# Graph attention on one core: the input rows of chunks 3 to 7 ordered by GpSimd in place of SP and ScalarE

## The chip, the cores and the metric

The kernel runs on one core of one Trainium2 chip. The metric is the device time in microseconds of one execution; lower is better. The engines are named PE (TensorE), DVE (VectorE), ACT (ScalarE), POOL (GpSimd) and SP (SyncE).

## What is computed

```python
def reference(x, adj, W, a):            # x 8192x128 f32, adj 8192x8192 int32, W 128x128, a 256x1
    h = jnp.maximum(_layernorm(x, axis=-1), 0.0)
    Wh = h @ W
    s1 = Wh @ a[:128, 0]
    s2 = Wh @ a[128:, 0]
    e = leaky_relu(s1[:, None] + s2[None, :], 0.2)
    attention = softmax(where(adj > 0, e, -9e15), axis=1)
    return x + elu(attention @ Wh)
```

## The kernel before

The 8192 rows are cut into 8 chunks of 1024 (8 tiles of 128 rows), and the output rows into 8 bands of 1024. Each chunk of x is normalised, turned, multiplied with W and kept in SBUF as `wh`. For each band and each of 64 tiles of 128 source rows, DVE makes one weight tile of 128x1024 (`weigh`, L762) out of the band's row factors, the source's column factors and the adjacency gate, and PE multiplies it with `wh` into PSUM (`multiply`, L1056): 8 matmuls a tile. The first band is different: it is worked off while the chunks are still being prepared, and its first chunk goes in two halves (`weigh_half` L750, `weigh_other_half` L756; `multiply_half` L1079).

The adjacency comes in units of 2 MB (4 loads of 512 KB, called `raw`, `load_unit`, L196), two units to a chunk and band. SP orders the loads of partition groups 0 and 1, ACT those of groups 2 and 3. ACT makes gate bytes of a unit (L455), DVE turns them (L738). Unit 0 is special: ACT makes one half of its gates (L488), DVE the other (`second_words`, L743), and both wait for all four of its loads.

The rows of x (tile `xs`) come by `load_x` (L187), four loads of 128 KB to a chunk, one for each partition group. Chunks 0 to 2 are loaded at the start, groups 0 and 1 by SP, 2 and 3 by ACT. For chunks 3 to 7 a table says behind which adjacency unit they are ordered:

```python
ROWS_BEHIND = {0: 3, 2: 4, 4: 5, 6: 6, 8: 7}
```

The statistics of a chunk are made by DVE (`statistics`, L633), which waits for all four loads of the chunk. For chunks 2 and up the inverse standard deviation is made by POOL (`late_variances(n)`). It has two parts: a head of six small operations (L318 to L323) that signals `late_ready`, and then, after DVE has made a first guess (`seeds(n)`, L659 and L660, which waits for `late_ready`), fourteen small operations that refine it (L329 to L334). POOL then normalises chunk 2 (`normalise(2, 0)`, `normalise(2, 1)`, L305 and L306), ACT the later chunks (L409).

Every engine works off its own instructions in the order of the program. POOL's order is: the halves of chunks 0 and 1 that it normalises, `late_variances(2)`, chunk 2's normalising, and then `late_variances(3)` to `late_variances(7)`. DVE's order from unit 0 on is: L743, four L695/L697, `seeds(2)`, the first turn, `weigh_half` 0 to 7 with `statistics(3)` between them, `weigh_other_half` 0 and 1, `seeds(3)`, `weigh_other_half` 2 to 7, and then chunk 1's `weigh` with `seeds(4)` behind its first tile.

Of the kernel before, what the change touches and what calls it, by code (L numbers as in the profile page):

```python
# [31 lines left out]
RAW_SLOTS = 4  # L32
# [6 lines left out]
def graph_attention(nc, x, adj, w, a, out):  # L39
# [3 lines left out]
    CHUNKS = N // CHUNK  # L43
# [7 lines left out]
    GATHER = QUAD  # L51
    EARLY = 2
    AHEAD = 2

    ROWS_BEHIND = {0: 3, 2: 4, 4: 5, 6: 6, 8: 7}
    NORM = float(F) ** 0.5
    assert F == P and BANDS % 2 == 0 and BANDS == CHUNKS and UNITS % RAW_SLOTS == 0 and STEPS % WT_SLOTS == 0
    assert STEPS == 2 * GROUP and TILES == WB * QUAD
# [3 lines left out]
    with ExitStack() as ctx:  # L62
# [122 lines left out]
        def load_x(eng, k, group):  # L185
            part = slice(group * SQ, (group + 1) * SQ)
            eng.dma_start(xs[part, k * STEPS:(k + 1) * STEPS, :].rearrange("p (w b) f -> p w (b f)", b=QUAD),  # L187
                          x_runs[group, k]).then_inc(x_in[k], 16)
# [21 lines left out]

        @block.sync
        def _(sp):
            def load_rows(k, groups):
                for group in groups:
                    load_x(sp, k, group)

            sp.dma_start(wext[:, 0:F], w).then_inc(w_in, 16)
            for group in (0, 1):
                load_x(sp, 0, group)
            for k in range(2):  # L220
                sp.dma_start(a21[:, 1 - k:2 - k], a[k * F:(k + 1) * F, :]).then_inc(a_in, 16)
            for k in range(1, EARLY + 1):
                for group in (0, 1):
                    load_x(sp, k, group)
            for u in range(RAW_SLOTS):
                load_unit(sp, 0, u, (0, 1))
                if u in ROWS_BEHIND:
                    load_rows(ROWS_BEHIND[u], (0, 1))

            def safe_path():  # L230
                def band_of_loads(band, half, rows=True):
                    for u in range(UNITS):
                        sp.wait_ge(gate_ready, band * UNITS + (u - RAW_SLOTS + 1))
                        load_unit(sp, band, u, (0, 1))
                        if u == UNITS - 4 and rows:

                            sp.wait_ge(r_stored, 16)
                            sp.wait_ge(weights_ready, band * BAND_STEPS + 1)
                            sp.dma_start(rbc[:, 1 - half, :], r_runs[bass.ds(band + 1, 1), :].to_broadcast([P, BAND]))\
                                .then_inc(r_in, 16)  # L240
                        if u == UNITS - 1:
                            sp.wait_ge(out_ready, band)
                            store_band(sp, band - 1, range(4), out_done)

                for u in range(RAW_SLOTS, UNITS):
                    sp.wait_ge(gate_ready, u - RAW_SLOTS + 1)
                    load_unit(sp, 0, u, (0, 1))
                    if u in ROWS_BEHIND:
                        load_rows(ROWS_BEHIND[u], (0, 1))
                band_of_loads(1, 1)  # L250
                with sp.Fori(1, BANDS // 2 - 1) as pair:
                    for half in range(2):
                        band_of_loads(pair * 2 + half, half)
                band_of_loads(BANDS - 2, 0)
                band_of_loads(BANDS - 1, 1, rows=False)
                for h in range(2):
                    sp.wait_ge(last_ready, h + 1)
                    for group in (0, 1):
                        part = slice(group * SQ, (group + 1) * SQ)
                        sp.dma_start(out_runs[group][:, BANDS - 1, h, :], obuf[part, h * UNIT:(h + 1) * UNIT])\  # L260
                            .then_inc(out_done, 16)
                sp.wait_ge(out_done, (BANDS - 1) * 64 + 128)

            def general_path():
                for k in range(EARLY + 1 + RAW_SLOTS // 2, CHUNKS):
                    load_rows(k, range(4))
                for k in range(RAW_SLOTS):
                    sp.wait_ge(raw_in[k], 64)
                with sp.Fori(0, BANDS) as k:
                    for t in range(TILES):  # L270
                        sp.wait_ge(g_adj_free, k * TILES + (t + 1))
                        for group in range(4):
                            sp.dma_start(adj_rows[group * SQ:(group + 1) * SQ, :],
                                         adj_tiles[group, t // QUAD, t % QUAD][:, bass.ds(k, 1), :]
                                         .rearrange("y k j -> y (k j)")).then_inc(g_adj, 16)

            with sp.If(safe(sp)):
                safe_path()
                sp.nop()
            with sp.Else():  # L280
                general_path()
                sp.nop()
            sp.nop()

        @block.gpsimd
        def _(pool):
# [14 lines left out]
            def normalise(n, odd):  # L301
                row = [P, GROUP, F]
                t = slice((2 * n + odd) * GROUP, (2 * n + odd + 1) * GROUP)
                to = xn[n % 2][:, odd * GROUP:(odd + 1) * GROUP, :]
                link(nc.gpsimd.tensor_tensor(to, xs[:, t, :], mean[:, t].unsqueeze(2).to_broadcast(row), ALU.subtract))  # L305
                nc.gpsimd.tensor_tensor(to, to, scale[:, t].unsqueeze(2).to_broadcast(row), ALU.mult).then_inc(xn_pool, 1)  # L306

            pool.wait_ge(norm_ready, 1)
            normalise(0, 1)
            pool.wait_ge(norm_ready, 2)  # L310
            normalise(1, 0)
            normalise(1, 1)

            def late_variances(n):
                pool.wait_ge(stats_done, 2 * n + 2)
# [24 lines left out]
            pool.wait_ge(xt_ready, 2)  # L340
            normalise(EARLY, 0)
            normalise(EARLY, 1)
            for n in range(EARLY + 1, CHUNKS):
                late_variances(n)
            base = links[0]

            def general_path():
# [48 lines left out]
        def _(act):  # L396
# [41 lines left out]
            act.wait_ge(norms_done, 1)  # L438
            nc.scalar.activation(bound[:, :], ps[:, 1, 0:2], ACT.Sqrt, scale=float(F)).then_inc(bound_ready, 1)
            normalise(0, 0)  # L440
            for group in (2, 3):
                load_x(act, 3, group)
            load_unit(act, 0, 1, (2, 3))
            deviations(1)
            relu(0)
# [3 lines left out]
            def safe_path():  # L449
# [43 lines left out]
                def load_ahead(u):  # L493

                    ahead = u + AHEAD
                    if ahead >= RAW_SLOTS:
                        act.wait_ge(gate_ready, ahead - RAW_SLOTS + 1)
                    load_unit(act, ahead // UNITS, ahead % UNITS, (2, 3))
                    load_rows(ahead)

                def load_rows(u):
                    if u in ROWS_BEHIND:
                        for group in (2, 3):
                            load_x(act, ROWS_BEHIND[u], group)

                def first_band():
                    source_factors(0)
                    source_factors(1)
                    first_words()
                    load_rows(2)  # L510
                    exp_rows(0)
                    relu(2)
                    relu(3)
# [71 lines left out]

            def general_path():
                load_unit(act, 0, 3, (2, 3))
                for group in (2, 3):
                    load_x(act, 4, group)
                for n in range(1, CHUNKS):  # L590
                    if n > EARLY:
                        normalise(n, 0)
# [633 lines left out]
```

## Time and profile before

| | us |
|---|---|
| median of 3 runs (978.61 to 980.67) | 979.72 |
| the profiled execution, its time | 979.24 |
| its span, first to last instruction | 977.6 |
| PE busy | 949.5 |
| DVE busy | 845.0 |
| ACT busy | 528.9 |
| POOL busy | 60.0 |

The page of the profile gives busy times over the whole span. PE is near its whole span, and POOL only works in the first 105 us. What the start-up costs is read from the chain of waits and from the timeline of the first 60 us. Instructions that issue DMAs are not counted as busy; the timeline shows them for SP and ACT as SPq and ACTq, with the time for which the issue held the queue.

### The profile page before, as it was taken

To read this page: it belongs to the slowest core of one execution; us is meant where nothing else is said; L and a number is where in the kernel's file an instruction comes from. 1 tells how busy PE (TensorE), PEld (TensorE's weight loads), DVE (VectorE), ACT (ScalarE), POOL (GpSimd) and SP (SyncE) were. 2 spreads that over 40 slices of the span, in tenths; PEclk is the share of its full clock that TensorE was granted. 3 is DMA by queue.
4 is the path that set the end of the run, shared out by engine and by line. 5 is a ranking of instruction groups with operands and counts; after the bars stand their busy time and mean duration, and the time that the engine had idled before them with its cause. 6 is when DMAs were issued, how large, how long until landed. Compare 5 with 4: busy or idle time off the path is not lost.

```text
span 977.6 us, 21311 instructions
## 1 busy us (share of the span) xinstructions
PE 949.5 (97%) x8432; PEld 945.6 (97%) x8432; DVE 845.0 (86%) x841; ACT 528.9 (54%) x358; POOL 60.0 (6%) x140
## 2 busy tenths in 40 slices
PE   3899999999999999999999999999999999999996
PEld 3899999999999999999999999999999999999995
DVE  5999889898889988898888988889888988889885
ACT  3788654665456545465446554564554654465520
POOL 3764200000000000000000000000000000000000
PEclk8999999999999999999999999999999999999998
DMA  9999999999999999999999999999999999999700
GB/s 270 324 345 340 310 249 296 330 279 355 327 300 264 313 333 303 292 265 333 326 294 279 288 354 297 289 267 312 331 313 264 286 341 316 285 287 286 221 0 24
DMA packets 276945, 280.73 MB, mean 287 GB/s; under 512 B 9696, under 2 KB 272032, under 8 KB 276896
## 3 DMA queue, kind: packets, MB, share of 16 engines
q1 hardware_dynamic: 140176, 143.48, 53.2%
q10 hardware_dynamic: 136720, 136.63, 50.2%
q8 instruction: 27, 0.44, 0.2%
q14 instruction: 22, 0.18, 0.1%
HBM read 275.84 MB, written 4.23 MB: 286 GB/s over the span
## 4 chain that ended last, share of the span: by engine, by line
PE 94%; DVE 2%; DMA 1%; POOL 1%; SPq 0%; issue 0%; POOLq 0%
PE ps L1056 92%; DMA raw<-in_adj 1%; PE ps L1028 1%; PE ps L1018 0%; PE ps L1065 0%; DVE weights L756 0%; POOL big L305 0%; SPq L187 0%; DVE big L738 0%; POOL big L306 0%; DVE wh L695 0%; DVE big L881 0%; DVE stats L633 0%; POOL root L331 0%; DVE big L892 0%
## 5 line engine op out<-in xcount | busy, mean ns | idle before, releaser
L1056 PE MATMUL ps<-wh,weights 128*128 (+1 forms) x8064 | 905.0, 275 | 1.1 <-DVE weights L762 1.1
L1056 PEld LDWEIGHTS ps<-wh,weights 128*128 128x128 f32 x8064 | 903.1, 192 | 1.8 <-issue 1.2
L762 DVE SCALAR_TENSOR_TENSOR weights<-big,beta 128x1024 f32<-128x1024 f32 x504 | 636.2, 1274 | 108.5 <-PE ps L1056 106.9
L455 ACT ACTIVATE gate<-raw 128x4096 uint8<-128x4096 int32 x127 | 460.2, 3624 | 360.3 <-DVE big L738 324.0
L738 DVE STREAM_TRANSPOSE big<-gate 128x1024 int32<-128x1024 int32 x128 | 158.5, 1238 | 0.0
L482 ACT ACTIVATE big<-ps,rden 128x128 f32<-128x128 f32 x56 | 23.1, 412 | 14.8 <-issue 14.8
L483 ACT ACTIVATE big<-ps,rden 128x128 f32<-128x128 f32 x56 | 23.4, 418 | 0.0
L578 ACT ACTIVATE big<-big 128x512 f32<-128x512 f32 x2 | 1.3, 630 | 33.7 <-DVE big L881 33.7
L1079 PE MATMUL ps<-wh,weights 128*128 128x129 f32 x128 | 16.7, 280 | 2.1 <-DVE weights L756 1.2
L1079 PEld LDWEIGHTS ps<-wh,weights 128*128 128x128 f32 x128 | 15.1, 191 | 3.4 <-DVE weights L756 2.2
L1028 PE MATMUL ps<-wext,big 128*128 128x130 f32 x128 | 16.5, 282 | 0.4 <-issue 0.4
L1028 PEld LDWEIGHTS ps<-wext,big 128*128 128x128 f32 x128 | 15.6, 198 | 0.8 <-issue 0.8
L633 DVE BATCH_NORM_STATS2 stats<-xs 128x6 f32<-128x128 f32 x64 | 13.6, 279 | 2.0 <-DMA xs<-in_x 1.7
L417 ACT ACTIVATE big<-ps 128x512 f32<-128x512 f32 x16 | 9.5, 592 | 5.1 <-PE ps L1018 4.9
L428 ACT ACTIVATE wh<-ps,bias 128x4 f32<-128x4 f32 x16 | 4.2, 264 | 13.6 <-PE ps L1028 13.3
L695 DVE TENSOR_TENSOR wh<-ps,wh 128x512 f32<-128x512 f32 x16 | 10.8, 676 | 0.2
L409 ACT ACTIVATE obuf<-xs,shift,scale 128x128 f32<-128x128 f32 x24 | 9.5, 484 | 0.0
L799 DVE TENSOR_TENSOR big<-big 128x1024 f32<-128x1024 f32 x7 | 8.5, 1219 | 0.0
L804 DVE TENSOR_TENSOR obuf<-big,xs 128x1024 f32<-128x1024 f32 x7 | 8.5, 1218 | 0.0
L330 POOL TENSOR_TENSOR root<-root,late_var 128x8 f32<-128x8 f32 x18 | 8.4, 467 | 1.4
L409 ACT ACTIVATE big<-xs,shift,scale 128x128 f32<-128x128 f32 x20 | 8.0, 484 | 0.0
L1040 PE MATMUL ps<-identf,zcol 128*128 128x128 f32 x16 | 3.0, 349 | 4.8 <-DVE zcol L702 4.8
(96 smaller groups left out, 141.3 us busy)
## 6 DMA issues: line engine op xcount, KB each, us to landing
raw<-in_adj ACTq DMA_DIRECT2D x256, 512.0 KB, 11.1
raw<-in_adj SPq DMA_DIRECT2D x256, 512.0 KB, 11.2
out_x<-obuf SPq DMA_DIRECT2D x28, 128.0 KB, 10.6
big<-r_rows SPq DMA_DIRECT2D x6, 512.0 KB, 13.6
xs<-in_x ACTq DMA_DIRECT2D x16, 128.0 KB, 9.7
xs<-in_x SPq DMA_DIRECT2D x16, 128.0 KB, 9.7
out_x<-obuf SPq DMA_DIRECT2D x4, 64.0 KB, 1.7
out_x<-obuf ACTq DMA_DIRECT2D x4, 64.0 KB, 2.0
```

Of the source, the lines that this page charges most:

```text
L409: ins = nc.scalar.activation(xn[n % 2][:, odd * GROUP + u, :], xs[:, t, :], ACT.Identity, bias=shift[:, t:t + 1], scale=scale[:, t:t + 1])
L417: nc.scalar.activation(ht[:, g % 2, :], ps[:, xt_bank(g), :], ACT.Relu, scale=NORM, accum_out=hsum[:, g:g + 1]).then_inc(ht_ready, 1)
L455: nc.scalar.activation(gate[:, u % GATE_SLOTS, :, :], raw[:, u % RAW_SLOTS, :, :], ACT.Sign)\
L482: nc.scalar.activation(hbuf[:, rows], columns, ACT.Copy, scale=by)
L483: ins = nc.scalar.activation(ebuf[:, rows], columns, ACT.Exp, scale=by)
L633: ins = nc.vector.bn_stats(stats[:, t, :], xs[:, t, :])
L695: nc.vector.tensor_tensor(to[:, :, :, 0:F], source[:, :, :, 0:F], to[:, :, :, F:FD].to_broadcast([P, 2, 2, F]), ALU.mult)
L738: return nc.vector.transpose(turned[:, chunk, :, half * UNIT:(half + 1) * UNIT], words)
L762: nc.vector.scalar_tensor_tensor(weights[:, v % WT_SLOTS, :], rbc[:, half, :], beta[:, bass.ds(jt, 1)], turned_bytes[:, chunk, v // QUAD, ...
L1028: ins = nc.tensor.matmul(product_banks(g)[:, u // 2, u % 2 * FE:(u % 2 + 1) * FE], ht[:, g % 2, u * P:(u + 1) * P], wext[:, :], start=True ...
L1056: ins = nc.tensor.matmul(acc[half][:, t // BANK_TILES, t % BANK_TILES, 0:FD], weights[:, u % WT_SLOTS, t * P:(t + 1) * P], moving, start=s ...
L1079: ins = nc.tensor.matmul(acc[0][:, t // BANK_TILES, t % BANK_TILES, 0:FD], weights[:, v % WT_SLOTS, t * P:(t + 1) * P], wh[:, v, 0:FD], st ...
```

## The change

The table `ROWS_BEHIND` and all loads of chunks 3 to 7 by SP and ACT go. POOL orders all four loads of these chunks: chunks 3 and 4 between its normalising of chunk 1 and `late_variances(2)`, chunk 5 between its normalising of chunk 2 and `late_variances(3)`, chunk 6 behind `late_variances(3)`, chunk 7 behind `late_variances(4)`. Sizes, partitions, semaphores and what waits for them stay the same: twenty loads of 128 KB.

```diff
-    ROWS_BEHIND = {0: 3, 2: 4, 4: 5, 6: 6, 8: 7}
...
         @block.sync
...
             for u in range(RAW_SLOTS):
                 load_unit(sp, 0, u, (0, 1))
-                if u in ROWS_BEHIND:
-                    load_rows(ROWS_BEHIND[u], (0, 1))
...
         @block.gpsimd
...
+            def load_rows(k):
+                for group in range(4):
+                    load_x(pool, k, group)
+
             pool.wait_ge(norm_ready, 1)
             normalise(0, 1)
             pool.wait_ge(norm_ready, 2)
             normalise(1, 0)
             normalise(1, 1)
+            load_rows(3)
+            load_rows(4)
...
             pool.wait_ge(xt_ready, 2)
             normalise(EARLY, 0)
             normalise(EARLY, 1)
+            load_rows(5)
             for n in range(EARLY + 1, CHUNKS):
                 late_variances(n)
+                if n + 3 < CHUNKS:
+                    load_rows(n + 3)
...
         @block.scalar
...
             normalise(0, 0)
-            for group in (2, 3):
-                load_x(act, 3, group)
             load_unit(act, 0, 1, (2, 3))
...
                     load_unit(act, ahead // UNITS, ahead % UNITS, (2, 3))
-                    load_rows(ahead)
...
                     first_words()
-                    load_rows(2)
                     exp_rows(0)
```

POOL's queue at the end of its work on chunk 1, before the change (`obuf` holds the normalised rows of chunk 1; `late_dif` to `late_var` are the head of `late_variances(2)`):

```order
L306 TENSOR_TENSOR obuf<-obuf,scale 128x512
L318 TENSOR_TENSOR late_dif<-stats 128x8
L319 TENSOR_TENSOR late_var<-stats 128x8
L320 TENSOR_TENSOR late_total<-stats 128x8
L321 TENSOR_TENSOR late_dif<-late_dif 128x8
```

And of the changed kernel at the same place (its line numbers are lower by 12 from the top of POOL's program, by 6 behind its `load_rows`):

```order
L294 TENSOR_TENSOR obuf<-obuf,scale 128x512
L185 DMA xs<-in_x 32x2x512 x8
L312 TENSOR_TENSOR late_dif<-stats 128x8
L313 TENSOR_TENSOR late_var<-stats 128x8
L314 TENSOR_TENSOR late_total<-stats 128x8
```

Eight DMA issues now stand between the normalising of chunk 1 and the head of `late_variances(2)`.

POOL's queue at the end of its normalising of chunk 2, whose rows lie in `big`, before the change:

```order
L306 TENSOR_TENSOR big<-big,scale 128x512
L305 TENSOR_TENSOR big<-xs,mean 128x512
L306 TENSOR_TENSOR big<-big,scale 128x512
L318 TENSOR_TENSOR late_dif<-stats 128x8
L319 TENSOR_TENSOR late_var<-stats 128x8
```

And with the change:

```order
L294 TENSOR_TENSOR big<-big,scale 128x512
L293 TENSOR_TENSOR big<-xs,mean 128x512
L294 TENSOR_TENSOR big<-big,scale 128x512
L185 DMA xs<-in_x 32x2x512 x4
L312 TENSOR_TENSOR late_dif<-stats 128x8
```

Four issues stand ahead of the head of `late_variances(3)`; four more each stand ahead of those of `late_variances(4)` and `late_variances(5)`.

SP's queue at the start, before the change:

```order
L187 DMA xs<-in_x 32x2x512 x4
L196 DMA raw<-in_adj 32x16x256 x2
L187 DMA xs<-in_x 32x2x512 x2
L196 DMA raw<-in_adj 32x16x256 x4
L187 DMA xs<-in_x 32x2x512 x2
L196 DMA raw<-in_adj 32x16x256 x2
L207 TENSOR_LOAD flag
```

And with the change:

```order
L185 DMA xs<-in_x 32x2x512 x4
L194 DMA raw<-in_adj 32x16x256 x8
L205 TENSOR_LOAD flag
L205 ISA x2
L265 COMPARE_AND_BRANCH
```

The adjacency loads now follow one another without rows between them.

## Rows read from the trace of the kernel before

**Rows 1.** The page: the chain that ended last, by engine.

```profile
PE 94%; DVE 2%; DMA 1%; POOL 1%; SPq 0%; issue 0%; POOLq 0%
```

**Rows 2.** The chain that ended last: start, length (us), what.

```profile
6.01 14.08 DMA raw<-in_adj
...
37.55 0.18 DVE seed L659
...
48.79 2.02 PE ps L1056 x16
```

**Rows 3.** Timeline of DVE: start, length (us), instruction, [idle before <- releaser].

```profile
20.11 1.23 DVE L743 TENSOR_SCALAR gate<-raw 128x2048 uint8<-128x2048 int32 x1 [4.98 <-DMA raw<-in_adj]
...
22.84 0.16 DVE L659 TENSOR_SCALAR seed<-late_var 128x8 int32<-128x8 int32 x1
...
26.04 0.87 DVE L633 BATCH_NORM_STATS2 stats<-xs 128x6 f32<-128x128 f32 x4
...
34.40 2.04 DVE L756 SCALAR_TENSOR_TENSOR weights<-big,beta 128x512 f32<-128x512 f32 x2
37.55 0.17 DVE L659 TENSOR_SCALAR seed<-late_var 128x8 int32<-128x8 int32 x1 [1.11 <-POOL late_var L323]
...
48.56 0.16 DVE L659 TENSOR_SCALAR seed<-late_var 128x8 int32<-128x8 int32 x1
...
48.84 1.28 DVE L762 SCALAR_TENSOR_TENSOR weights<-big,beta 128x1024 f32<-128x1024 f32 x1
...
64.73 0.17 DVE L659 TENSOR_SCALAR seed<-late_var 128x8 int32<-128x8 int32 x1
```

**Rows 4.** Timeline of POOL around the head of `late_variances(2)`.

```profile
17.70 0.21 POOL L318 TENSOR_TENSOR late_dif<-stats 128x8 f32<-128x8 f32 x1
...
18.88 0.20 POOL L323 TENSOR_TENSOR late_var<-late_var,late_dif 128x8 f32<-128x8 f32 x1
23.29 0.20 POOL L329 TENSOR_TENSOR root<-seed 128x8 f32<-128x8 f32 x1 [4.21 <-DVE seed L660]
```

**Rows 5.** Timeline of POOL around the heads of `late_variances(3)` to `late_variances(5)`.

```profile
35.19 0.66 POOL L318 TENSOR_TENSOR late_dif<-stats 128x8 f32<-128x8 f32 x1
35.81 0.69 POOL L319 TENSOR_TENSOR late_var<-stats 128x8 f32<-128x8 f32 x1
...
37.32 0.20 POOL L323 TENSOR_TENSOR late_var<-late_var,late_dif 128x8 f32<-128x8 f32 x1
...
43.65 0.23 POOL L334 TENSOR_SCALAR shift<-root 128x8 f32<-128x8 f32 x1
45.60 0.64 POOL L318 TENSOR_TENSOR late_dif<-stats 128x8 f32<-128x8 f32 x1 [1.72 <-DVE stats L633]
...
47.21 0.20 POOL L323 TENSOR_TENSOR late_var<-late_var,late_dif 128x8 f32<-128x8 f32 x1
...
57.80 1.17 POOL L318 TENSOR_TENSOR late_dif<-stats 128x8 f32<-128x8 f32 x1 [1.96 <-DVE stats L633]
...
60.98 0.20 POOL L323 TENSOR_TENSOR late_var<-late_var,late_dif 128x8 f32<-128x8 f32 x1
```

**Rows 6.** Timeline of PE in chunk 1 of the first band.

```profile
51.09 3.74 PE L1056 MATMUL ps<-wh,weights 128*128 128x129 f32 x32
```

**Rows 7.** Timeline of SP's DMA issues: start, length (us) of so many issues.

```profile
1.32 0.89 SPq L187 DMA_DIRECT2D xs<-in_x  x2
...
17.91 5.97 SPq L187 DMA_DIRECT2D xs<-in_x  x2
```

**Rows 8.** Tile xs: instructions, duration in ns (min/median/max), first and last start.

```profile
L187 ACTq DMA_DIRECT2D xs<-in_x x16: 317/446/1476, 0.9 to 64.3; - x16
...
L305 POOL TENSOR_TENSOR big<-xs,mean x3: 1038/1387/1486, 9.8 to 32.6; 128x512 f32<-128x512 f32 x3
```

**Rows 9.** DMA issues by line: count, KB each, median us from issue to landing.

```profile
xs<-in_x SPq DMA_DIRECT2D x16, 128.0 KB, 9.7
```

**Rows 10.** A stretch of 2 us: engines' busy us, PE's granted clock, DMA share, GB/s.

```profile
20.00:22.00 2.00, 0.35 (x2) 0.35 (x3) 1.90 (x4) 1.90 (x1) 0.00 (x0) 0.50 1.10 344
```

More of the change, by code:

```diff
@@ L212, in _ @@
         def _(sp):
-            def load_rows(k, groups):
-                for group in groups:
-                    load_x(sp, k, group)
             sp.dma_start(wext[:, 0:F], w).then_inc(w_in, 16)
@@ L247, in safe_path @@
                     load_unit(sp, 0, u, (0, 1))
-                    if u in ROWS_BEHIND:
-                        load_rows(ROWS_BEHIND[u], (0, 1))
                 band_of_loads(1, 1)
@@ L264, in general_path @@
             def general_path():
-                for k in range(EARLY + 1 + RAW_SLOTS // 2, CHUNKS):
-                    load_rows(k, range(4))
                 for k in range(RAW_SLOTS):
@@ L498, in load_ahead @@
                     load_unit(act, ahead // UNITS, ahead % UNITS, (2, 3))
-                    load_rows(ahead)
[L501 to L504, printed above, removed]
                 def first_band():
@@ L587, in general_path @@
                 load_unit(act, 0, 3, (2, 3))
-                for group in (2, 3):
-                    load_x(act, 4, group)
                 for n in range(1, CHUNKS):
```

## The prediction

> **What bounds the kernel now.** I first read the page's chain that ended last: 94% of it is PE [rows 1], so an edit that takes no work from PE can only move the time where PE does not yet run through. That is the start-up. The same chain in order of time shows what stands there [rows 2]: the last load of adjacency unit 0 is ordered at 6.01 and lands 14.08 us later, at 20.09; the chain then crosses DVE, POOL, and at 37.55 a first guess by DVE for chunk 3; from 48.79 on its pieces are PE's. Whatever delays the chain between 20 and 49 us delays the end one to one.
>
> The timelines then show the two strands that run there. DVE waits for unit 0 (4.98 us idle before 20.11), and reaches the guess for chunk 2 at 22.84 [rows 3]. POOL has made the head of chunk 2's variances long before: it runs from 17.70 to 19.08, and POOL then sits idle for 4.21 us until that guess [rows 4]. From 23.29 POOL works without a pause to the end of the head of chunk 3 at 37.52 [rows 5], and there DVE waits for it: 1.11 us of idle time before its guess at 37.55, released by POOL [rows 3]. So POOL has 3.76 us to spare before the guess for chunk 2 (22.84 less 19.08), and none between there and the guess for chunk 3. Both places are where the change puts DMA issues.
>
> **What the change removes.** Twenty issues leave SP and ACT. SP takes 0.45 us for one when its queue is short (0.89 for two) and 2.99 when its queue is long (5.97 for two) [rows 7]; ACT 0.32 to 1.48 [rows 8]. None of them is in front of the chain: SP's rows of chunk 3 stand behind its loads of unit 0, and ACT's behind its own. I count them at nothing; the 4.98 us wait of DVE for unit 0 [rows 3] covers ACT's. What remains is that the four loads of chunk 3 (4 x 128 KB [rows 9], 0.52 MB) no longer take DMA time beside the end of unit 0. At the 344 GB/s of that stretch [rows 10] all of it is worth 1.5 us, if unit 0 were delayed by each byte; it is worth nothing if unit 1 moves up into the same place, which it does, since the loads of unit 1 are next in both queues. Range for this term: minus 1.5 to 0. It counts only if POOL is not late by then, since DVE runs into the wait for POOL behind unit 0.
>
> **What it adds to POOL.** Let c be the time for which one issue holds POOL. No row of before has a DMA issue on POOL, so I bound c. From below: even a POOL operation on 8 elements takes 0.20 us [rows 4], and SP's quickest issue 0.45 [rows 7]. From above: the longest POOL operation here is 1.49 us [rows 8]. One load is 64 rows of 2 KB; if POOL makes their descriptors itself, in a loop over them, it is nearest to a POOL operation that loops over data, 1.04 us undisturbed [rows 8]. I take c = 1.04, with 0.45 and 1.49 as ends, and 0.20 as the extreme.
>
> The Trainium skill ("DMA: Bandwidth & Descriptors", section "Latency and other measured facts") gives about 1 us to the first byte on this path and blames the emission by GpSimd's cores; by it as c the sum below would be 7.5 us. No row here shows it.
>
> The terms:
> - Chunks 3 and 4, eight issues ahead of the head of chunk 2. The head ends 8c later and DVE does not need it before 22.84: 8c - 3.76 = 8.32 - 3.76 = **4.56**. Behind DVE's guess stand its first turn and all of `weigh_half`, so PE starves as well.
> - Chunk 5, four issues ahead of the head of chunk 3, with no slack: 4c = 4.16. Something comes back. This head took 2.33 us before (35.19 to 37.52) as its first two operations took 0.66 and 0.69 [rows 5], beside DVE's two-input operations that ran from 34.40 to 36.44 [rows 3]. The head of chunk 2, with DVE idle, took 1.38 [rows 4]. With the head moved behind 36.44, DVE is already idle: 0.95 less. Net **3.21**.
> - Chunk 6, four issues ahead of the head of chunk 4. POOL idled 1.72 us there [rows 5], and the head ended at 47.41, 1.15 before DVE's guess at 48.56 [rows 3]. Behind that guess the next weight tile ends at 50.12 [rows 3], and PE takes it at 51.09 [rows 6]: 0.97 more. 4.16 - 1.72 - 1.15 - 0.97 = **0.32**.
> - Chunk 7, four issues ahead of the head of chunk 5: POOL idled 1.96 there and was done 3.55 before DVE's guess (61.18 to 64.73) [rows 3, 5]. 5.51 covers 4.16: **0**.
>
> Sum 8.1 us. On the profiled execution's own 979.24 (a span of 977.6 and 1.6 around it) that gives **987.3**; against the median of 979.72 it lies half a us higher, so I say 987.5.
>
> Costs that I set at nothing, and their cover. *Rows that land later*: the fourth load of chunk 3 is now ordered at 17.70 + 4.16 = 21.9 and DVE reads it at 26.04 + 4.56 = 30.6. It has 8.7 us; the median to landing before was 9.7 [rows 9], behind adjacency loads in the same queue. Were it 9.7 again, DVE would be 1.0 late, hidden by its wait at the guess for chunk 3 (1.11 and term two). *PE's clock*: in 20 to 22 us, after PE had idled for want of unit 0, the granted clock was 0.50 [rows 10], the lower of the two levels (1.2 GHz). Term one and two each make PE idle for 3 to 5 us more, so it may fall again; up to 2 us, which the longer waits for POOL mostly hide. Both stay in the range.
>
> **A rule against it.** DMA share is 1.10 at 20 to 22 us [rows 10], so the engines that move bytes are full already and a third queue only divides them. The Trainium skill says the same ("DMA: Bandwidth & Descriptors", section "Issuing engines are not separate DMA queues"): ordering from several engines saves the issue time alone. By it no gain is to be had from bandwidth, as in my sum; the trace agrees with the full share.
>
> **The rivals.**
> - *The issue is cheap* (c at most 0.45, like SP's short queue). Term one is 3.6 - 3.76, nothing; term two 1.8 - 0.95 = 0.85; the rest is covered. 980.1 to 980.6: no change. For it: SP and ACT do it in 0.32 to 0.45 [rows 7, 8]. Against it: those are other engines, and POOL's small operations, 0.20 us each for 8 elements [rows 4], are slow ones. The loss passes 0.2% of the time, 1.96 us, where 12c - 4.71 = 1.96, at c = 0.56. 22%.
> - *Faster*: POOL passes its issues on without being held (c near 0.1), and unit 0 lands earlier by the whole 1.5 us of term "removed" or more, since the rows no longer share DMA time with it. 979.24 - 1.5 = 977.7, just short of 0.2%; it decides only if the chunk 2 head is also done by 21 us. Nothing in the profile speaks for c below 0.2. 4%.
> - *DVE holds POOL during the issues.* L743 makes 2048 elements in 1.23 us [rows 3], 0.60 ns each, against 1.02 / 512 = 2.0 ns for L756 (waits included) [rows 3]; it runs at 20.11, in the middle of POOL's eight issues. POOL's operations were held by DVE's at 35.19 and 35.81 [rows 5]. If L743 holds the issues for its whole length, term one grows by 1.23: 988.5 on the profiled scale. The Trainium skill has such a lock ("SBUF — State Buffer", section "A bandwidth-pool intuition that's wrong (but worth ruling out)"): a queue fed by GpSimd waits until a DVE copy ends. By that rule the time is that 988.5; no row here shows an issue in this state. 15%, inside the likeliest range.
> - *The queue fills*: an issue on POOL takes what SP's took with a long queue, 2.99 [rows 7]: 8 x 2.99 - 3.76 + 4 x 2.99 - 0.95 + 4 x 2.99 - 3.84 = 39.3 us, 1018. Against it: SP took 0.45 at first, with its own queue short [rows 7], and POOL's queue carries only rows. 4%.
>
> **How the numbers follow.** The likeliest case is c between 0.56 and 1.49, with or without the lock: 55% and 15%, together 70%, and its own range is 981.2 (1.96 above 979.24) to 995.8: at c = 1.49 the terms are 8.16, 5.01 and 2.12, 15.3, and with the lock 16.5. The cheap issue has 22%, faster 4%, the full queue 4%. The range of 80% starts in the cheap case, at 980.2, and ends at 996. A change under 0.2% can't be told from none by a measurement of this kernel. Faster 0.04, same 0.22, slower 0.74.
>
> **What will show it.** In the changed kernel's timeline POOL should have a gap of about 8.3 us between its second L306 of chunk 1 and the head of chunk 2, with issues in it, and one of about 4.2 ahead of the head of chunk 3. DVE should wait about 4.6 us for POOL ahead of its first guess, and about 4.3 ahead of its second (1.11 and 3.21). PE's unbroken work should start at about 57 instead of 48.79, and from there the distance to the end should be the same to within 1 us. The forecast is wrong if the head of chunk 2 still ends by 22.8, or if DVE waits behind 25 us for rows of x and not for POOL.

## The result and the profile after

The change makes the kernel slower: 984.48 us median of 6 runs (983.39 to 984.76) against 980.19 (978.61 to 981.77) for the kernel before on the same chip, a ratio of 1.0043, 95% interval 1.0033 to 1.0053. That is 4.3 us where 8.1 were forecast. The profiled execution took 984.26 us with a span of 982.6, 5.0 more than before.

The page of the changed kernel, from its busy times, its queues, its chain that ended last, its groups and its DMA issues:

```profile
PE 952.9 (97%) x8432; PEld 948.8 (97%) x8432; DVE 844.2 (86%) x841; ACT 529.0 (54%) x358; POOL 71.9 (7%) x160
...
q1 hardware_dynamic: 139376, 142.17, 52.4%
q10 hardware_dynamic: 135920, 135.32, 49.3%
q0 software_dynamic: 960, 2.62, 1.0%
...
PE 91%; DMA 6%; DVE 1%; SPq 0%; issue 0%; ACT 0%; ACTq 0%
...
L185 POOL DMA_DIRECT2D xs<-in_x x20 | 11.8, 597 | 1.2 <-POOL shift L328 1.2
```

POOL is busy 11.9 us longer, and the twenty issues are 11.8 of it: 597 ns each (on POOL, unlike SP and ACT, the page counts an issue as busy time). The loads have a queue of their own, q0, which carries 2.62 MB beside SP's and ACT's 277. The chain that was 94% PE and 1% DMA [rows 1] is now 91% PE and 6% DMA. In order of time the pieces of the chain that are not PE are these (start, length in us, what):

```profile
6.18 13.29 DMA raw<-in_adj
19.49 1.23 DVE gate L729
...
25.41 17.75 DMA raw<-in_adj
43.18 0.59 ACT gate L450
43.81 18.10 DMA raw<-in_adj
61.93 0.59 ACT gate L450
62.56 14.12 DMA raw<-in_adj
76.70 0.59 ACT gate L450
...
80.22 0.68 ACT big L414 x2
```

Here the reader sees where the time went. Before, the chain left the DMA at 20.09 and never came back to it in the start-up [rows 2]. Now it goes from 25 to 77 us through three loads of adjacency, each 14 to 18 us under way. They are ACT's loads of units 3, 5 and 7. ACT's program puts the loads of unit 5 right behind the gate of unit 3 and those of unit 7 behind the gate of unit 5 (`load_ahead` behind `form_gates`), so that a late gate makes the next load late as well; their buffers had been free for 10 us and more. POOL is not on it. PE, which before ran on from 48.79 [rows 2], starts its work on chunk 1 at 51.15, but falls back again behind it, for want of what ACT makes (timeline of PE; the idle time and its releaser in brackets):

```profile
51.15 2.02 PE L1042 MATMUL ps<-wh,weights 128*128 128x129 f32 x16 [1.06 <-DVE weights L748]
...
81.03 0.63 PE L1004 MATMUL ps<-identf,big 128*128 128x128 f32 x4 [1.31 <-ACT big L414]
```

PE is 2.36 us late at the first of these rows. The turn at 81.03 stood at 76.06 in the trace before, so it is 4.97 late, and it stays so: a turn at 131.93 stood at 126.93. About half of the loss arises before 51 us, the other half between 51 and 81.

POOL's and DVE's timelines show the half that was forecast. First POOL, with the starts of the heads of `late_variances(2)` and `(3)`:

```profile
17.16 5.24 POOL L185 DMA_DIRECT2D xs<-in_x  x8
22.42 0.22 POOL L312 TENSOR_TENSOR late_dif<-stats 128x8 f32<-128x8 f32 x1
...
36.27 2.20 POOL L185 DMA_DIRECT2D xs<-in_x  x4
38.49 0.23 POOL L312 TENSOR_TENSOR late_dif<-stats 128x8 f32<-128x8 f32 x1
```

The timeline of DVE: unit 0, the guesses for chunks 2 and 3, and the turn of a late gate:

```profile
19.49 1.23 DVE L729 TENSOR_SCALAR gate<-raw 128x2048 uint8<-128x2048 int32 x1 [4.88 <-DMA raw<-in_adj]
...
23.84 0.17 DVE L645 TENSOR_SCALAR seed<-late_var 128x8 int32<-128x8 int32 x1 [1.52 <-POOL late_var L317]
...
39.91 0.17 DVE L645 TENSOR_SCALAR seed<-late_var 128x8 int32<-128x8 int32 x1 [1.88 <-POOL late_var L317]
...
65.58 1.25 DVE L724 STREAM_TRANSPOSE big<-gate 128x1024 int32<-128x1024 int32 x1 [2.41 <-ACT gate L450]
```

The issues stand in both gaps, and DVE waits for POOL behind both, 1.52 and 1.88 us. The last row is a wait that the trace of before does not have in the start-up: DVE had nothing to turn, since the gate was late.

One thing in the first gap was read from tile `xs`, window by window. Seven of the eight issues took 533 to 753 ns. The one that started at 19.5 took 1328 and ended at about 20.83, and DVE's L729 ran from 19.49 to 20.72:

```profile
L185 POOL DMA_DIRECT2D xs<-in_x x1: 1328/1328/1328, 19.5 to 19.5; - x1
```

That is the rival of DVE's hold on the issues, and it is there. It cost 0.79 us (1328 less 536), less than L729's whole length, since the issue's own work is part of it.

What the queue costs shows in stretches. The row of the whole start-up, 20 to 80 us, before (engines' busy us, granted clock, DMA share, GB/s):

```profile
20.00:80.00 60.00, 55.20 (x464) 53.71 (x465) 58.17 (x104) 45.32 (x55) 36.70 (x85) 0.95 1.10 336
```

and after:

```profile
20.00:80.00 60.00, 54.46 (x428) 52.72 (x428) 51.12 (x96) 40.25 (x50) 44.80 (x102) 0.90 1.10 310
```

The share of busy DMA time is the same, 1.10, and 26 GB/s less is moved: 1.56 MB in 60 us, or 4.5 us at the 344 GB/s of [rows 10]. Most of it happens where POOL's loads move (another part under **Open**, below). The DMA view of 22 to 26 us after (packets, MB, share of 16 engines):

```profile
DMA packets 732, 1.09 MB, mean 272 GB/s; under 512 B 79, under 2 KB 596, under 8 KB 732
...
q0 software_dynamic: 206, 0.56, 50.5%
q1 hardware_dynamic: 265, 0.26, 28.6%
q10 hardware_dynamic: 261, 0.27, 28.1%
```

Before, the same 4 us moved 1.39 MB at 347 GB/s. So two things come together: less is moved in all, and half of it is rows. Adjacency gets 0.53 MB. The rows also come earlier than before: POOL orders those of chunks 6 and 7 at 46.87 and 59.28, where SP ordered its half at 48.80 and 62.62 and ACT at 49.87 and 63.66, each behind a unit in the same queue. In a queue of their own they no longer wait for that unit.

### The profile page after: what moved, and what is told of

The parts are those of the page before. It is cut to its first block, busy times and chain, and to the rows that moved or that the text cites. A ratio compares the mean times of both kernels' runs of the same rounds, so it can differ in the third digit from the quotient of the medians.

```text
span 982.6 us, 21311 instructions
## 1 busy us (share of the span) xinstructions
PE 952.9 (97%) x8432; PEld 948.8 (97%) x8432; DVE 844.2 (86%) x841; ACT 529.0 (54%) x358; POOL 71.9 (7%) x160
## 3 DMA queue, kind: packets, MB, share of 16 engines
q0 software_dynamic: 960, 2.62, 1.0%
HBM read 275.84 MB, written 4.23 MB: 285 GB/s over the span
## 4 chain that ended last, share of the span: by engine, by line
PE 91%; DMA 6%; DVE 1%; SPq 0%; issue 0%; ACT 0%; ACTq 0%
PE ps L1042 89%; DMA raw<-in_adj 6%; PE ps L1014 1%; PE ps L1004 1%; PE ps L1051 0%; SPq L185 0%; PE ps L1026 0%; DVE big L867 0%; ACT gate L450 0%; DVE big L878 0%; DVE obuf L881 0%; ACT big L414 0%; DVE gate L729 0%; SPq L194 0%; SPq L215 0%
## 5 line engine op out<-in xcount | busy, mean ns | idle before, releaser
L185 POOL DMA_DIRECT2D xs<-in_x x20 | 11.8, 597 | 1.2 <-POOL shift L328 1.2
L1004 PE MATMUL ps<-identf,big 128*128 128x128 f32 x32 | 5.6, 312 | 3.1 <-ACT big L406 1.8
L736 DVE SCALAR_TENSOR_TENSOR weights<-big,beta 128x512 f32<-128x512 f32 x8 | 6.4, 834 | 2.2 <-PE ps L1065 2.0
```

Of the source, the lines that this page charges most:

```text
L1004: ins = nc.tensor.transpose(ps[:, xt_bank(g), u * P:(u + 1) * P], xn[g // 2 % 2][:, g % 2 * GROUP + u, :], identf[:, :])
```

## The experiments

The twelve kernels fall into five questions. Each timed one is compared with the kernel before on its own chip. The two times given are medians; the ratio behind them, with its 95% interval, is an estimate of its own and need not be their quotient. Where the two differ by much, both are named.

### What does an issue on POOL cost, and what does its queue do beside two others?

**A kernel of loads alone, three queues** (e6_queues). It is not the kernel: four stretches of loads with the forms of the kernel's, no computation, zeros as output.

```text
phase 0: adjacency by SP and ACT          phase 1: the same, and 16 loads of rows by POOL
phase 2: the same, and 4 of adjacency by POOL    phase 3: the same, and 16 of rows by SP and ACT
```

> A kernel of its own that only moves data (its output is zeros): four phases, each with four adjacency units (8 MB) by SP and ScalarE. Phase 0 nothing else, phase 1 sixteen row loads (2 MB) by GpSimd beside them, phase 2 one more adjacency unit (2 MB, rows of 1 KB) by GpSimd, phase 3 the sixteen row loads by SP and ScalarE. If the rows' larger pieces cost throughput, phases 1 and 3 fall from about 345 to 280 GB/s while rows move, and phase 2 does not. If GpSimd's queue costs it, phases 1 and 2 fall and phase 3 does not. If neither does, the fall in the changed kernel comes from elsewhere.

The windows of 4 us in phases 0, 1 and 2 (POOL busy, clock, DMA share, GB/s):

```profile
20.00:24.00 4.00, 0.00 (x0) 1.00 1.10 346
40.00:44.00 4.00, 0.00 (x0) 1.00 1.07 271
80.00:84.00 4.00, 0.00 (x0) 1.00 1.06 257
```

and the queues in the second of them:

```profile
q0 software_dynamic: 227, 0.64, 59.0%
q10 hardware_dynamic: 223, 0.23, 24.4%
q1 hardware_dynamic: 226, 0.22, 24.0%
```

Without any computation the throughput falls from 346 to 271 GB/s, as in the kernel. Each queue gets the same number of packets, 227, 223 and 226, but q0's are 2.8 KB on average and the others 1 KB, so q0 takes 59% of 1.09 MB. In phase 2 POOL's loads had the form of adjacency and it fell as far. In phase 3 the rows came by SP and ACT, at 331 to 345 GB/s from 116 us on (the first 8 us of that phase move 244 and 269, but each phase starts low: phase 0 with 219). So it is POOL's queue and not the form of the rows. The Trainium skill ("DMA: Bandwidth & Descriptors", section "Queues, rings and completion order") says that each DMA engine takes its queues in turn, a packet at a time; the equal counts agree.

**Queues alone** (e10_queues_alone), loads alone again, one queue at a time.

```text
1 load of rows by POOL | 16 by POOL | 16 by SP | adjacency by SP and ACT, and 1 load by POOL in the middle of it
```

> A kernel of its own that only moves data (its output is zeros): one row load by GpSimd alone, then sixteen by GpSimd alone, sixteen by SP alone, and one by GpSimd into a running stream of adjacency loads by SP and ScalarE. If the 4 to 5 us between GpSimd's issue and its first bytes is the queue's own, it is there alone as well; if it is the work that lies ahead in the other queues, the lone load moves within about 2 us and only the last one waits. If GpSimd's queue is slow by itself, its sixteen loads move at well under SP's rate.

The timeline of POOL:

```profile
7.97 0.67 POOL L34 DMA_DIRECT2D xs<-in_x  x1 [0.31 <-POOL zero L61]
10.93 8.44 POOL L34 DMA_DIRECT2D xs<-in_x  x16 [2.29 <-DMA xs<-in_x]
...
45.76 0.54 POOL L34 DMA_DIRECT2D xs<-in_x  x1 [26.40 <-DMA raw<-in_adj]
```

An issue holds POOL for 0.53 us (8.44 for 16), with no DVE at work. Alone, the first load has bytes under way between 9 and 10 us and has landed 2.7 us behind its issue. The one at 45.76 has its first bytes between 50 and 51 us, 4 to 5 behind its issue: a delay of the loaded engines, not of POOL's queue. The sixteen by POOL alone ran at 227 to 238 GB/s and those by SP alone at 211 to 259, so the queue is no slower than SP's at loads of this size. More could not show here: 128 KB every 0.53 us are 248 GB/s.

### Is the hold of POOL worth what its issues take?

**The hold without the traffic** (e4_hold_only): the kernel before, its rows by SP and ACT, and twenty small loads more on POOL at the changed kernel's places, each of 64 runs of 64 B into a spare tile.

```diff
+            def load_rows(k):
+                for group in range(4):
+                    pool.dma_start(spare[group * SQ:(group + 1) * SQ, k, :, :],
+                                   x_runs[group, k][:, :, 0:16]).then_inc(spare_in, 16)
```

> The kernel before with all its loads, and twenty extra loads by GpSimd at the places of the changed kernel, each with the same 64 rows but 64 bytes in a row in place of 2 KB, into a spare tile that nobody reads. It holds GpSimd like the change and moves next to nothing. Hold theory: as slow as the changed kernel, 984 to 984.5. Traffic theory: the hold alone, 2.4 us, 982 to 982.8, and gates of units 1 to 5 no later than the hold makes them.

982.66 against 980.10: 1.0028 (1.0016 to 1.0039), +2.7 us by the ratio and 2.6 between the medians. In POOL's timeline the issues take as long as those with 32 times the bytes:

```profile
18.07 5.43 POOL L311 DMA_DIRECT2D spare<-in_x  x8
...
37.60 2.20 POOL L311 DMA_DIRECT2D spare<-in_x  x4
```

DVE's guesses wait for POOL 1.00 and 3.04 us, PE starts at 52.47 and keeps that distance to the end, and POOL's issues stand on the chain that ended last: `18.12 5.37 POOL spare L311 x8`. The start-up moves 329 GB/s against 336 and no turn waits for a gate. The hold alone is worth 2.7 us.

**Each half of the change** (e1_pool_34: only chunks 3 and 4 by POOL; e2_pool_567: only 5 to 7), in cuts from the changed kernel.

```diff
-            load_rows(5)                    # e1: 5 to 7 again by SP and ACT
+    ROWS_BEHIND = {4: 5, 6: 6, 8: 7}
...
-            load_rows(3)                    # e2: 3 and 4 again by SP and ACT
-            load_rows(4)
+    ROWS_BEHIND = {0: 3, 2: 4}
```

> Only chunks 3 and 4 are ordered by GpSimd (eight issues ahead of the head of late_variances(2)); chunks 5 to 7 stay with SP and ScalarE as before. Hold theory (the whole loss of 4.3 us follows from the time for which the issues hold GpSimd, the later adjacency gates included): the first hold alone shifts DVE's guess for chunk 2 by about 1.0 us, and the guess for chunk 3 by the same, so about 981.2 us. Traffic theory (the hold costs 2.4 us, the other 2 us come from the rows' own queue, which takes DMA time from the adjacency units): the rows of chunks 3 and 4 still delay unit 1 to a gate start near 30 us in place of 27.2, so 982 to 983.5.

> Only chunks 5 to 7 are ordered by GpSimd, at the places of the changed kernel; chunks 3 and 4 stay with SP and ScalarE. Hold theory: four issues (2.2 us) ahead of the head of chunk 3, less the 0.95 us that this head gets back from an idle DVE: 1.25 us, 981.4. Traffic theory: that and a part of the late gates between 50 and 80 us, 982 to 983.

e1: 981.11 against 980.10, 1.0012 (1.0003 to 1.0021). e2: 982.59, 1.0029 (1.0019 to 1.0040). The large term of the forecast, chunks 3 and 4, is the small half: their wait of 2.05 us for POOL at the first guess is there (5.35 us of issues), PE's work on chunk 1 starts 1.58 us late in this execution, and 1.0 us is left of it between the medians. The traffic of the two chunks is there as well (283 GB/s in 22 to 26 us), and nothing on top of the hold shows. In e2 the places of chunks 6 and 7 had been put at 0.32 and 0, and it loses more. The timeline of ACT there:

```profile
60.31 3.62 ACT L460 ACTIVATE gate<-raw 128x4096 uint8<-128x4096 int32 x1 [5.24 <-DMA raw<-in_adj]
```

The wait is for adjacency, not for POOL, and DVE's turn behind it, at 63.96, waits 2.67 us for the gate.

### Does the traffic cost by itself?

**Chunks 6 and 7 alone** (e11_pool_67), where the hold is covered, and **chunk 7 alone** (e12_pool_7).

```diff
-    ROWS_BEHIND = {0: 3, 2: 4, 4: 5, 6: 6, 8: 7}
+    ROWS_BEHIND = {0: 3, 2: 4, 4: 5}
...
                 late_variances(n)
+                if 6 <= n + 3 < CHUNKS:     # e12: 7 <=, and 6: 6 stays in the table
+                    load_rows(n + 3)
```

> The kernel before, with only chunks 6 and 7 ordered by POOL, at the changed kernel's places for them (behind late_variances(3) and late_variances(4)); 3 to 5 by SP and ACT. At these places the hold costs nothing: four issues at 2.2 us lie in idle times of POOL of 1.72 and 1.96 us that were followed by more slack. If the hold of POOL is the whole of what the change costs: the time of the kernel before to 0.3 us, ratio 1.000. If the traffic of POOL's queue costs by itself: 1.5 to 2.5 us slower, ratio 1.0015 to 1.0025; 4-us stretches between 48 and 76 us fall to some 270 to 300 GB/s, and the gates at 55 to 66 us wait 2 to 5 us for adjacency.

> As the run before, but chunk 7 alone ordered by POOL (behind late_variances(4), about 57 us); 3 to 6 by SP and ACT. Hold as the only cost: no change. Traffic: one chunk instead of two, one stretch of about 3 us at 270 GB/s; if each chunk costs the same, half the loss of the run before, about 1 us, ratio 1.001; if a single late unit is absorbed by the four buffers of adjacency, nothing.

e11: 983.40 against 979.40, with 12 runs from 980.2 to 986.5; 1.0032 (1.0018 to 1.0046). Eight loads in places where POOL had time cost 3.1 us by the ratio (1.8 to 4.5) and 4.0 between the medians: the traffic theory's 1.5 to 2.5 is passed, and the hold theory's 0.3 is out. The guess for chunk 4 waits 0.67 us for POOL, the others not at all, and e4, which holds POOL at the same two places, lost no more there than 0.2 us (3.68 at 52.47, 3.9 at the end of its span). Its chain that ended last has the changed kernel's form:

```profile
26.84 15.40 DMA raw<-in_adj
42.26 0.61 ACT gate L461
42.92 19.52 DMA raw<-in_adj
62.46 0.59 ACT gate L461
63.09 14.27 DMA raw<-in_adj
77.39 0.59 ACT gate L461
```

The timeline of ACT, whose gate waits:

```profile
62.46 3.62 ACT L461 ACTIVATE gate<-raw 128x4096 uint8<-128x4096 int32 x1 [5.36 <-DMA raw<-in_adj]
```

DVE's turn behind it, at 66.11, waits 3.19 us. The two stretches in which POOL's loads move, behind its issues at 45.74 and 58.43, carry 289 and 294 GB/s:

```profile
52.00:56.00 4.00, 4.00 (x38) 4.00 (x37) 3.15 (x9) 3.09 (x1) 3.09 (x12) 1.00 1.06 289
64.00:68.00 4.00, 2.83 (x25) 2.64 (x25) 1.89 (x2) 4.00 (x6) 0.00 (x1) 1.00 1.09 294
```

The trace of before has 351 and 348 there. PE's work on chunk 1 starts 1.12 us late in this execution, 0.82 of it already at unit 0 (20.93 against 20.11), and the turn that was at 76.06 stands at 81.72, 5.66 late. So this execution lost 4.5 us behind its start; its time, 984.84, is one of the longer ones of the twelve.

Two things keep the 3.1 us from being the price of the traffic alone. The two stretches moved 0.46 MB less than before, which is 1.4 us at 344 GB/s. And the times of e11 go with PE's granted clock, of which each run has a mean: its four runs at 0.994 or more took 980.9 on average, against 979.0 for ten runs of the kernel before at that clock, 1.9 us; its seven at 0.992 or less took 984.7 against 980.7, 4.1 us. The groups are small and were formed after the fact, but at least some 2 us are there at either clock. How much of them is the lower throughput and how much the earlier place of the rows was not separated.

e12: 980.22 against 979.40, 1.0010 (0.9997 to 1.0023). Inconclusive: the interval holds nothing and half of e11's loss alike.

### What is left when the hold is taken away?

**Issues behind the heads** (e3_behind_heads: chunks 3 and 4 behind the head of `late_variances(2)`, 5 behind that of `(3)`), **in the gaps** (e5_in_the_gaps: chunk 3 ahead of the head of `(2)`, 4 and 5 behind the heads), and **rows in time as well** (e9_no_hold_in_time: as e5, with chunk 3 by SP and ACT).

```diff
-            load_rows(3)                    # e5 keeps this one
-            load_rows(4)
...
-            load_rows(5)
...
-            def late_variances(n):
+            def late_variances(n, rows=()):
...
                 ....then_inc(late_ready, 1)
+                for k in rows:
+                    load_rows(k)
...
-            late_variances(EARLY)
+            late_variances(EARLY, (3, 4))   # e5, e9: (4,)
...
-                late_variances(n)
+                late_variances(n, (5,) if n == EARLY + 1 else ())
```

> All loads of the changed kernel on GpSimd, but chunks 3 and 4 behind the head of late_variances(2) and chunk 5 behind that of late_variances(3), where GpSimd waits for DVE anyway. Hold theory: the eight issues (5.2 us) no longer fit wholly into GpSimd's idle 4.2 us, so about 0.5 to 1 us, 980.7 to 981.2. Traffic theory: the rows still move in their own queue, the late gates stay, 982 to 983.

> All rows of chunks 3 to 7 on GpSimd, with its issues where it has time: chunk 3 ahead of the head of late_variances(2) (2.6 us of 3.76 to spare), chunk 4 behind that head (in GpSimd's wait for DVE), chunk 5 behind the head of late_variances(3), 6 and 7 as in the changed kernel. Hold theory: next to nothing is lost up to 49 us, so 980 to 980.8. Traffic theory: the rows still move by GpSimd's queue and take DMA time from the adjacency, DVE waits for gates between 55 and 85 us by about 2.6 us, so 982.3 to 983.3. A third way, rows too late: DVE waits for rows of chunk 3 or 4 as it did for 2.64 us where all eight issues stood behind the head.

> Chunk 3's rows by SP and ScalarE as before; chunks 4 to 7 by GpSimd where nothing waits for it: chunk 4 behind the head of late_variances(2), chunk 5 behind that of late_variances(3), 6 and 7 as in the changed kernel. No hold on the path and no rows late. If GpSimd's queue costs the adjacency DMA time (272 in place of 347 GB/s while it moves, some 0.7 us for each chunk), gates come late between 45 and 80 us and it takes 981.5 to 983. If the hold is all that a change like this costs once rows are in time, 980 to 980.5.

e3: 984.29, 1.0050 (1.0036 to 1.0064). e5: 984.75 against 980.05, 1.0048 (1.0035 to 1.0062). e9: 984.31 against 980.08, 1.0039 (1.0025 to 1.0054); its profiled execution, at 988.22, is the longest of its five. In all three the guesses wait at most 0.94 us for POOL, and none gains on the changed kernel; all three lost more than either theory had expected. The clock is not the reason in e9: its three runs at a mean granted clock of 0.994 or more took 982.9 to 984.3, and the one of the kernel before at such a clock 979.1. In e3 the rows of chunk 3 are now late (timeline of DVE):

```profile
28.92 0.87 DVE L618 BATCH_NORM_STATS2 stats<-xs 128x6 f32<-128x128 f32 x4 [2.64 <-DMA xs<-in_x]
```

In e5 that wait is 1.69, in e9 it is gone, and there a gate waits 6.51 us for adjacency at 57.52. (Behind that wait PE stood idle for 4.54 us and then ran at a granted clock of 0.50, 1.2 GHz, from 64 to 68 us, which is part of this execution's 988.22.) e3's chain has again three loads of 17.55, 17.45 and 14.26 us. By the ratios that is 2.7 us for the hold alone (1.6 to 3.8), 3.1 for the traffic of two chunks alone (1.8 to 4.5), 4.2 for all of both (3.2 to 5.2), and 3.8 to 4.9 with the hold taken out. So hold and traffic lie at least in part beside one another: without the hold nothing is won back.

### Is there something to gain in the loads of SP and ACT?

**All rows on SP** (e7_rows_on_sp) and **ACT's rows of chunk 3 and its loads of units 1 and 2 later** (e8_act_loads_later), both from the kernel before.

```diff
-                    load_rows(ROWS_BEHIND[u], (0, 1))       # e7: SP takes all four, ACT none
+                    load_rows(ROWS_BEHIND[u], range(4))
...
-            for group in (2, 3):                            # e8: ACT's, moved behind its
-                load_x(act, 3, group)                       # work on chunk 1
-            load_unit(act, 0, 1, (2, 3))
```

> The kernel before with all four row loads of chunks 3 to 7 on SP at SP's places, ScalarE freed of them. The prediction took the issues that leave ScalarE as worth nothing: 980, within 0.2%. Were ScalarE's row issues on the path, it would be faster by up to 2 us.

> The kernel before with ScalarE's loads of chunk 3's rows and of units 1 and 2 ordered only at about 16.5 us, ahead of its source factors, in place of 10 to 14. If unit 0's last load (SP's, 14.1 us to landing) is slow because ScalarE's next loads share the DMA engines with it, unit 0 lands 1.5 to 2.9 us earlier and the kernel takes 977.5 to 978.7; unit 1 lands no later than 25.8. If not, or if unit 1 gets late by as much, 980.

e7: 984.90, 1.0051 (1.0035 to 1.0067), as slow as the change without any issue on POOL. ACT's gate at 45.45 waits 4.22 us for adjacency, and PE behind it (timeline of PE):

```profile
51.81 3.78 PE L1045 MATMUL ps<-wh,weights 128*128 128x129 f32 x16 [3.55 <-DVE weights L751]
```

A gate needs both halves of its unit, and SP's half now lies behind twice the rows. From 28 to 44 us, 231 to 293 GB/s moved. The even split of the rows over the two queues is worth as much as the whole loss. Part of that is PE's clock: behind its wait it ran at a granted clock of 0.50 (52 to 56 us), and the sixteen matmuls of the row above took 3.78 us where they took 2.02 before [rows 2].

e8: 983.01, 1.0031 (1.0019 to 1.0043). DVE uses unit 0 at 19.45, no earlier than in e1, e2 or e5, and the issues stand in front of ACT's own work instead: DVE waits 4.23 us for ACT's `beta` at 24.91. Neither beats the kernel before, and no run here does.

## Why the prediction was half right

**Right: the place and the mechanism of the hold.** POOL's issues stand in the two gaps named, DVE waits for POOL at the guesses for chunks 2 and 3, and chunks 6 and 7 wait for nothing of POOL's that counts (0.37 us at 51.38). The term for what the change removes, minus 1.5 to 0, is neither shown nor ruled out: unit 0 is used at 19.24 to 20.26 in the four kernels in which chunk 3's rows have left SP and ACT (after, e1, e3, e5; mean 19.6) and at 19.44 to 21.11 in six that leave them in place (before, e2, e4, e9, e11, e12; mean 20.4), one execution of each.

**Mis-sized: c.** Taken as 1.04, measured as 0.53, near the lower end of 0.45 and not near the POOL operation that loops over data. The 1 us that the Trainium skill gives ("DMA: Bandwidth & Descriptors", section "Latency and other measured facts") is a latency and no hold: in e10 the bytes of a load on idle engines are under way 1 to 2 us behind its issue, and the issue holds POOL for half of one. With what the batches took, the terms come out as 5.24 - 3.76 = 1.48 for chunks 3 and 4, 2.20 - 0.95 = 1.25 for chunk 5, and nothing for 6 and 7: 2.7 in place of 8.1, and e4 measures 2.7. DVE waits 1.52 and 1.88, not 4.6 and 4.3; PE's work starts at 51.15, not at 57.

**Luck: the time.** With c = 0.53 the prediction's own sum, 12c - 4.71, gives 1.65 us and 980.9, which is its case of no change. The measured 984.48 lies in its likeliest range, 981.2 to 995.8, because the lock and the late adjacency came on top, of which one stood outside the sum and the other had no price at all.

**The lock: right as a mechanism.** It was given 15% and 1.23 us. In all six kernels with an issue under way beside DVE's first gates, that issue is the long one, 1.17 to 1.58 us, and ends about 0.1 us behind DVE's operation: L729 from 19.49 to 20.72 and the issue to 20.83; in e3 L728 to 21.49 and the issue to 21.58. In e2 and e11 nothing is issued there, and the longest issue takes 0.75 and 0.77. The Trainium skill ("SBUF — State Buffer", section "A bandwidth-pool intuition that's wrong (but worth ruling out)") has it so. Not every operation of DVE does it: the four issues from 46.87 took 2.19 us while DVE was busy throughout. Its price is 0.79 us of the 1.48. Without it, chunks 3 and 4 would be worth 0.7.

**Failed: "the engines that move bytes are full already and a third queue only divides them".** From the DMA share of 1.10 it was concluded that the transfer of the rows costs the same in any queue, and rows were counted at nothing but their lateness. The share stays at 1.07 to 1.10 and yet the engines move 271 in place of 346 GB/s, and q0 gets 59% of that. Nothing in the sum had a price for late adjacency. By e11 it is worth 3.1 us (1.8 to 4.5) with the hold out of the way, some 2 of them at an equal clock. For the same reason "from there the distance to the end should be the same to within 1 us" is wrong: it grew by 2.6.

The rule that was weighed, of the Trainium skill ("DMA: Bandwidth & Descriptors", section "Issuing engines are not separate DMA queues") agrees with the trace in that no bandwidth was gained. The measurement in e6 goes further: loads from a third engine did not merely interleave, they took 75 of 346 GB/s away.

**The rivals.** The cheap issue (c at most 0.45, 980.1 to 980.6) was nearest in c and lacks 4 us for the same reason: no rival had a price for what the rows' queue takes from the adjacency. The rival of a faster kernel and that of the full queue (2.99 us an issue) are out with c. (The sums for c = 1.49 and c = 2.99 leave out chunk 7, which would add 0.45 and 6.45 us; nothing hangs on it.)

**Open.** Why the throughput falls with three queues at work: in phase 0 of e6 a packet of 1 KB takes 51 ns of an engine (55.4% of 16 engines for 4 us over 701 packets), beside q0 it takes 70 (24.4% over 223), and no run tells which part of the path is shared. What one chunk's traffic costs stays between nothing and 2.3 us.

There is a second kind of low stretch, without POOL's loads. Every timed kernel here but e8 has 4 us between 36 and 44 with 199 to 245 GB/s, the kernel before too, and the DMA view shows that ACT's queue then moves next to nothing for a part of them. The changed kernel in 40 to 42 us, 214 GB/s in all:

```profile
q1 hardware_dynamic: 429, 0.43, 112.6%
q10 hardware_dynamic: 2, 0.00, 0.4%
```

SP's queue alone keeps the engines busy at 214 GB/s. ACT's queue moves hardly a packet from 38 to 43.5 us, though ACT ordered its next loads at 37.26; in the kernel before it is 36.5 to 39.5, with loads ordered at 34.10. Why they move only 5 to 6 us behind their order is not shown. ACT orders them 3.2 us later because they stand behind work that waits for a turn by PE, and PE makes that turn at 36.52 in place of 33.37. PE had begun only 0.26 us later, but at the lower clock, after a pause of 1.69 us in place of 0.82, and it had no pause from there to that turn in either trace (after, then before):

```profile
26.40 3.78 PE L1065 MATMUL ps<-wh,weights 128*128 128x129 f32 x16 [1.69 <-DVE weights L736]
...
26.14 2.02 PE L1079 MATMUL ps<-wh,weights 128*128 128x129 f32 x16 [0.82 <-DVE weights L750]
```

The granted clock from 24 to 32 us was 0.50 after (1.2 GHz), and 0.78 and then 1.00 before. Up to 51 us this costs nothing, as the prediction had it: it made DVE wait 2.05 us for PE at 33.15, but DVE still had to wait for POOL at 39.91, and from that guess to PE's work on chunk 1 it takes 11.24 us in both traces. By way of ACT's loads it may have a part in the second half of the loss, which no run here separates from the traffic's. e11's execution has the same dip, to 43.5 us and ahead of POOL's first issue at 45.74, so its trace does not show the traffic alone.

## What to carry to other kernels

A full share of DMA time says that the engines are occupied, not that bytes flow: read GB/s beside it, queue by queue, and in a kernel fed by two balanced queues price a third queue by what it takes from the other two, in all and in turns of packets. Price a moved issue by the place (what waits behind it on its new engine), and ask of each place whether it is still covered when the transfers come late. Where two costs lie side by side, taking one away brings nothing, so try each alone on the kernel before as well as without it on the kernel after.

## What the hardware showed that was not expected

- An issue of 64 runs on POOL holds it for 0.53 us, the same for runs of 64 B and of 2 KB; one of adjacency, with 512 runs, took 0.71 to 0.97 us in e6.
- POOL's queue in the stream of two others: 346 to 271 GB/s, at equal counts of packets. Alone it moves as much as SP's with loads of 128 KB (227 to 238 and 211 to 259 GB/s).
- SP's queue alone, with adjacency: 199 to 214 GB/s at a DMA share of 1.12 to 1.13 (40 to 42 us of the changed kernel, e9 and e11), where SP's and ACT's together move 346 at 1.10 (e6).
- A load by POOL has its first bytes 1 to 2 us behind its issue on idle engines, and 4 to 5 on busy ones.
- DVE's int32 to uint8 operation of 2048 elements holds an issue of POOL until about 0.1 us behind its own end; the transposes, statistics and two-input operations that ran beside later issues did not.
